# Adding the second-layer bias of 16 experts: a product with a row of ones, or VectorE at its read of the output

### Which function is being tuned?

```python
xin = jnp.einsum('tec,td->ecd', dispatch, xt)
h = jnp.einsum('ecd,edf->ecf', xin, fc1_w) + fc1_b[:, None, :]
h = jax.nn.gelu(h, approximate=False)
eout = jnp.einsum('ecf,efd->ecd', h, fc2_w) + fc2_b[:, None, :]
eout = eout * (1.0 - MOE_TOKEN_DROPOUT)
moe_out = jnp.einsum('tec,ecd->td', combine, eout).reshape(b, s, D)
```

### What does the change do?

The bias is loaded into all 128 partitions, in a whole slot of the arena (slot 8) in place of its first partition: the same 2048 values 128 times, 1 MB in place of 8 KB. DVE multiplies it by 0.8 once, behind the gates and ahead of the first expert's input, having waited for `moe_loaded` to be 48 (`dve_link` waits for the operation's own end). In `down` the product with the row of ones goes; the first of the 4 products opens the accumulation. In `outputs` the multiplication by 0.8 becomes a multiplication and an addition of the scaled bias row of the expert, repeated for both halves of the slots.

```diff
-        fc2_b = arena[0:1, 8, :]
+        fc2_b = slot(8)
+        KEPT_SHARE = 1.0 - 0.2
...
-            e.dma_start(fc2_b, a["L0_ffn_fc2_b"].rearrange("(a e) n -> a (e n)", a=1)).then_inc(moe_loaded, 16)
+            e.dma_start(fc2_b, row_of(a["L0_ffn_fc2_b"].rearrange("e n -> (e n)"))).then_inc(moe_loaded, 16)
...
-                    e.matmul(o, ones_row[:, :], fc2_b[:, x * D:(x + 1) * D], start=True, stop=False)
                     for k in range(KF):
-                        i = e.matmul(o, h_exp[:, b, k, s * P:(s + 1) * P], fc2(x)[:, k, :], start=False, stop=(k == KF - 1))
+                        i = e.matmul(o, h_exp[:, b, k, s * P:(s + 1) * P], fc2(x)[:, k, :], start=(k == 0), stop=(k == KF - 1))
...
-                e.tensor_scalar(y_exp[:, b, :, :], psum_ab[b][:, 3 * CW:3 * CW + CAP].rearrange("p (s d) -> p s d", d=D),
-                                1.0 - 0.2, None, ALU.mult).then_inc(y_exp_ready, 1)
-
+                e.scalar_tensor_tensor(y_exp[:, b, :, :], psum_ab[b][:, 3 * CW:3 * CW + CAP].rearrange("p (s d) -> p s d", d=D), KEPT_SHARE,
+                                       fc2_b[:, x * D:(x + 1) * D].unsqueeze(1).to_broadcast([P, ST, D]), ALU.mult, ALU.add).then_inc(y_exp_ready, 1)
+
+            e.wait_ge(moe_loaded, 48)
+            dve_link(e, e.tensor_scalar(fc2_b, fc2_b, KEPT_SHARE, None, ALU.mult))
             inputs(0)
             inputs(1)
```

### What does the profiler show before the change?

One profiled execution on the slowest core, in us unless ns is written; L12 is line 12 of the kernel. 1 busy time (PEld: TensorE's weight loads), 2 busy tenths in 40 slices (PEclk: granted clock), 3 DMA queues, 4 the chain that ended last, 5 costly groups with the idle time before them and its releaser, 6 DMA issues.

```text
span 1854.7 us, 28301 instructions
## 1 busy us (share of the span) xinstructions
PE 1523.8 (82%) x8090; PEld 660.1 (36%) x8090; DVE 1259.6 (68%) x2836; ACT 916.6 (49%) x1791; POOL 435.8 (23%) x293
## 2 busy tenths in 40 slices
PE   6667666769999999997219644999999999869999
PEld 2222222413333333333218521233333333246665
DVE  8799998678888888861601145888888888134444
ACT  4733232417777777775003231477777777621111
POOL 6499897010001100001150250011010011100000
PEclk9888799859999999997559855799999999969999
DMA  2112122231111111200611143112111111000001
GB/s 74 37 68 80 68 80 81 56 93 33 54 40 39 52 39 39 52 14 2 187 51 52 44 75 84 40 40 53 40 39 51 39 39 39 1 18 18 17 17 31
DMA packets 67539, 91.66 MB, mean 49 GB/s; under 512 B 14041, under 2 KB 50081, under 8 KB 67457
## 3 DMA queue, kind: packets, MB, share of 16 engines
q1 hardware_dynamic: 65426, 86.66, 16.4%
q0 software_dynamic: 2048, 4.20, 1.2%
HBM read 74.50 MB, written 16.32 MB: 49 GB/s over the span
## 4 chain that ended last, share of the span: by engine, by line
PE 68%; DVE 20%; ACT 5%; POOL 3%; issue 2%; DMA 1%; SPq 1%; DVEq 0%; POOLq 0%; ACTq 0%
PE psum_a L1036 17%; PE psum_a L1018 15%; PE psum_b L1006 12%; DVE arena L631 6%; DVE arena L598 4%; PE psum_a L1748 3%; PE psum_b L1748 3%; PE psum_b L1757 2%; ACT psum_a L522 2%; PE psum_a L1757 2%; POOL expert_inputs L1510 2%; DVE extra L1306 2%; PE psum_a L1021 2%; PE psum_a L351 1%; DVE extra L1303 1%
## 5 line engine op out<-in xcount | busy, mean ns | idle before, releaser
L1184 ACT ACTIVATE arena<-psum_a 128x512 f32<-128x512 f32 (+3 forms) x1280 | 595.3, 537 | 207.4 <-PE psum_a L1018 102.4
L1306 DVE TENSOR_REDUCE extra<-psum_b 128x1 f32<-128x512 f32 x768 | 486.8, 684 | 71.6 <-PE psum_b L1006 69.8
L1006 PE MATMUL psum_b<-arena 72*128 72x512 bf16 (+3 forms) x1280 | 423.3, 368 | 33.3 <-DMA arena<-k_parts 31.6
L1018 PE MATMUL psum_a<-arena 75*128 75x512 bf16 (+3 forms) x1280 | 415.9, 353 | 3.7 <-ACT arena L1184 3.7
L1036 PE MATMUL psum_a<-arena,extra 128*32 128x512 f32 x2560 | 342.7, 607 | 1.8 <-ACT arena L1184 1.4
L1303 DVE CUSTOM_DVE_ANT_0 extra<-psum_b,mask_q 128x512 bf16<-128x512 f32 (+3 forms) x512 | 224.6, 487 | 74.0 <-PE psum_b L1006 60.9
L1018 PEld LDWEIGHTS psum_a<-arena 75*128 75x128 bf16 x1280 | 118.6, 98 | 351.0 <-ACT arena L1184 287.1
L336 POOL TENSOR_TENSOR arena<-arena,extra 128x1024 f32<-128x1024 f32 x48 | 170.7, 3569 | 41.1 <-DVE arena L631 28.9
L921 POOL TENSOR_TENSOR arena<-arena 128x512 f32<-128x512 f32 x64 | 81.6, 1276 | 415.0 <-ACT arena L1175 281.1
L1006 PEld LDWEIGHTS psum_b<-arena 72*128 72x128 bf16 x1280 | 118.9, 100 | 152.9 <-DMA arena<-k_parts 32.1
L1175 ACT ACTIVATE arena<-psum_a 128x512 f32<-128x512 f32 x128 | 76.4, 597 | 93.8 <-PE psum_a L1036 93.8
(11 more groups left out here) (306 smaller groups left out, 1700.9 us busy)
## 6 DMA issues: line engine op xcount, KB each, us to landing
arena<-q_parts SPq DMA_DIRECT2D x192, 96.0 KB
arena<-k_parts SPq DMA_DIRECT2D x192, 96.0 KB
extra<-c_rows SPq DMA_DIRECT2D x32, 512.0 KB, 3.5
arena<-in_L_ffn_fc_w_dram SPq DMA_DIRECT2D x32, 256.0 KB, 6.3
k_parts<-arena SPq DMA_DIRECT2D x40, 128.0 KB, 2.4
q_parts<-arena SPq DMA_DIRECT2D x24, 128.0 KB, 2.4
arena<-in_L_ffn_w_dram SPq DMA_DIRECT2D x24, 128.0 KB, 2.2
expert_inputs<-zeros SPq DMA_DIRECT2D x4, 512.0 KB, 6.0
```

The source lines that it names most:

```text
L1006: m = e.matmul(ps[:, at:at + width], s.mq[0:ROWS, b, i * P:(i + 1) * P], s.mk[0:ROWS, b, c * CW:c * CW + width], start=True, stop=True)
L1018: m = e.matmul(score_bank(p)[:, at:at + width], s.ek[0:ROWS + 3, b, j * P:(j + 1) * P], s.eq[0:ROWS + 3, b, (c + 1) * CW - width:(c + 1) * ...
L1184: m = e.activation(probabilities(s, b, kind, quad, k, width), score_bank(p)[:, at:at + width], ACT.Exp)
L1306: m = e.tensor_reduce(s.mpart[:, i, c:c + 1], ps[:, at:at + length], AX.X, ALU.max)
```

### How long did it take before?

| what | value |
|---|---|
| median of 3 runs | 1856.46 us (1856.46 to 1858.47) |
| the profiled execution | 1856.66 us |
| its span, first to last instruction | 1854.7 us |
| mean granted clock of PE in it | 0.893 of full |
| PE busy | 1523.8 us (82%) |
| DVE busy | 1259.6 us (68%) |
| ACT busy | 916.6 us (49%) |
| POOL busy | 435.8 us (23%) |

### What happened to the run time?

New time over old: 0.9903, so faster.

The changed kernel takes 1840.16 us (median; 1839.33 to 1841.02) where the kernel before takes 1856.89 in the same measurement. The ratio measured over the runs is 0.9903, with a 95% interval of 0.9891 to 0.9914, which is 16 to 20 us less; the two medians lie 16.7 us apart (0.9910). The forecast of 1837.9 from 1856.46 was 0.9900 and 18.6 us less. The profiled execution took 1839.33 us, its span is 1837.6.

A forecast was written before the change was run, and what follows sets the result against it. PE was taken to bound the experts, without gaps. Saving 19.5 us on bias products and losing 0.9 to the scaling gave 18.6 us off 1856.46, so 1837.9 us; forecast 1835.5 to 1840 at 0.74, range 1834 to 1845.

The forecast's parts named there:

- main term: Experts on PE: without the bias products a second layer goes from 3.00 to 1.78 us, saving 19.5 us over 16 experts.
- load rival: Experts: input loads landing after 3.0 us become the bound, 6 us given back, 1843.9 us; chance 0.13 for 1840 to 1844.
- The bias products: Experts' second layer: removing 32 pairs saves 1.22 us an expert, 19.5 us in all, ends 13.1 and 19.8.
- The input load: Experts' store-and-load loop: landings of 2.1 to 2.6 us leave 0.34 us of room; cost nothing, upper end 0.8 us.
- first rival: Experts' second layer: the extra belongs to opening an accumulation, so only 7.1 to 13.1 us go, 1844.3 to 1850.3; chance 0.08.
- second rival: Experts: stores and loads standing closer stretch input landings to 3.0 us, 6 us given back; chance 0.13 for 1840 to 1844.
- The read of the output: Experts' output from PSUM: multiply and add takes as long as the multiply, 424 against 425 ns; cost 0.
- the load: Bias load at the start, 1 MB: lands at 882.4 to 885.9, before PE's transpose at 895.22 waits on it; cost 0.
- The scaling and POOL: Behind the gates: DVE's bias scaling meets POOL's scatter of 924.94 and loses 0.9 us, ends 0 and 1.4.
- the row of 1076.20: POOL's indirect DMA that took 1.87 us while DVE ran a conversion; 0.92 lost, used to price the scaling.
- Sum: Whole kernel: 19.5 saved less 0.9 lost gives 18.6 us, so 1837.9 us.

The follow-up runs named there:

- e6: Changed kernel with SP's load of expert x + 2 issued ahead of the store of x - 2; 1839.91 us, 0.9910 of before.
- e1: Kernel before without the bias products and nothing in their place, so the second-layer bias is left out; 1838.39 us, ratio 0.9886.
- e3: Kernel before with the bias in all partitions and its products over all 128 rows, a block of 1/128 replacing the ones; 1844.55 us, ratio 0.9925.
- e4: Kernel before with the bias in all partitions and its products over 64 rows, a block of 1/64 replacing the ones; 1858.36 us, ratio 1.0007.
- e2: Kernel before with the bias loaded into all 128 partitions, the products still reading the first; 1858.14 us, ratio 1.0000.
- e5: Changed kernel with the bias scaling and its wait moved ahead of DVE's wait for the router's products; 1842.23 us, ratio 0.9920.

### Why was the prediction right?

The main term was right, in size and by its mechanism. The median still lies 0.16 us above the 1835.5 to 1840 that the prediction gave 0.74, in the band of its load rival, and loads that came late are the largest part of the miss.

- **The bias products.** 1.22 us an expert was right: an expert went from 4.95 to 3.73 us (e6: 976.42 to 980.15). Taking the price from the second mixture's second layer rather than from the pairs' own 0.41 is what set it right; by the pairs alone the experts would have given 13.1 us. e1 shows the term alone, e3 and e4 its reason: loads that don't run ahead next to an operand of another height. The first rival fell with e3.
- **The ends of that term.** The first second layer, which begins when ACT is done, takes 2.05 and the last 1.94, not 1.78; the first took more than 3.00 before as well (3.07). This is 0.35 us of the 19.5, by the stretches (1.22 forecast, 1.03 measured to expert 3; 18.30 forecast for the other 15, 18.14 in e6).
- **The input load.** Here the step failed: the loop was costed at nothing with 0.34 us to spare, on landings of 2.1 to 2.6 us. Two landings of the changed kernel went to 3.20 and 2.92, and B lost 0.98 us. The room itself was a little larger, 0.43, since between a landing and its turn there are 0.04 us here, not the 0.14 of the first input; the two turns came 0.57 and 0.29 late. The prediction took 2.6 for the longest landing; the longer ones stand where a fetch of instructions meets the issue (e6), and for that it had no term. The second rival named the place, but not the size (two loads late, not all) nor the reason (not stores and loads that stand closer). And 12 loads stand behind a store, not 13.
- **The read of the output** cost nothing, **the load** cost nothing (e2), as forecast.
- **The scaling and POOL.** 0.9 lost by the row of 1076.20, measured 0.83 in the scatter and 0.91 in A (44.79 less e5's 43.88). The size was right, the reading of the row was not whole: without a delay that gather would have ended near 1077.15, before the conversion of 1077.26 began, so the conversion can't have begun the delay. What ran when the gather started is the operation ahead:

```profile
1075.99 1.23 DVE L1259 TENSOR_TENSOR arena<-arena 128x1024 f32<-128x1024 f32 x1 [8.47 <-ACT arena L1142]
```

The gather ended 0.85 us behind this operation, as the scatter ended 0.83 behind the scaling, so it is a collision of the same kind, and that made it a good price; the prediction had not chosen it for that. The 0.1 to 0.2 that the prediction worked out from the Trainium skill's page "SBUF — State Buffer" would have been too little.

- **Sum.** 18.6 forecast; the span lost 17.1. Of the 1.5 between, 0.98 is the late loads and 0.35 the ends, less than 0.1 the scatter (0.98 in A for 0.9 forecast), 0.11 what lies before and behind (-0.15 and +0.26).

### What carries over to other kernels?

A small product of another height between full ones is priced by what its neighbours lose as well: look whether the weight loads beside it begin ahead of their products, and take the price from a stage of the same shape that lacks it. When the engine that ends last gets shorter, the next loop's slack has to hold for its slowest turn, not its median; here a store and a load in one queue had some 0.4 us left, two of twelve issues were longer than that allowed, and moving the load one expert ahead cost nothing. A large VectorE operation from SBUF belongs where POOL issues no indirect DMA (e5 won back 0.9 us).

### What did the runs show of the hardware that was not expected?

- A product over 64 rows costs exactly what one over a single row costs between full ones, 0.41 us a pair with 0.20 more for the eight behind it (1.09 for 0.89), and over 128 rows 0.22 with nothing more. The cost is at the change of height: between two products of 64 rows the load runs 0.11 us ahead as between full ones.
- SP's issue of one and the same load takes 0.47 us mostly and 0.57 to 1.79 in 20 of 192 cases, by which its landing is late (3.20 us with an issue of 1.48, 2.92 with 1.08). In each of the 20 a packet of 16 KB from a queue of the kind "instruction" was under way, and the issue ended 0.38 to 0.41 us behind it.
- Four VectorE operations in a row stretched two scatters by 1.38 and 1.26 us and were not slowed themselves.
